# Feed-forward and second-attention weights copied to bf16 in DRAM during the first attention, and loaded from the copies

**Profiler page.** How to read it: one execution, slowest core, us unless ns; L and a number is a source line. 1 busy time by engine, 2 the same in 40 slices (tenths; PEclk the granted TensorE clock), 3 DMA queues, 4 the chain that set the end, 5 groups by cost and what they waited for, 6 DMA issues and landing times.

```text
span 4086.7 us, 63734 instructions; the slowest of 8 cores (4010.4 to 4086.7 us)
## 1 busy us (share of the span) xinstructions
PE 3544.2 (87%) x22022; PEld 1917.8 (47%) x22022; DVE 1696.3 (42%) x3340; ACT 1926.3 (47%) x2540; POOL 879.3 (22%) x932
## 2 busy tenths in 40 slices
PE   4789888988987487899873999999999999999996
PEld 2422222222222233344342677677776767776772
DVE  4322352452552505054735444344434433443445
ACT  3599989989898021231120333333333333333332
POOL 2300100100100100220011333343343334333430
PEclk9899999999999699999965999999999999999996
DMA  5299797695992367767561151525152332642214
GB/s 150 67 118 113 83 113 84 78 111 60 104 112 34 62 117 139 134 114 126 112 193 40 32 155 32 160 42 155 32 154 49 94 94 47 189 123 37 43 27 175
DMA packets 121430, 398.87 MB, mean 98 GB/s; under 512 B 66204, under 2 KB 66460, under 8 KB 97316
## 3 DMA queue, kind: packets, MB, share of 16 engines
q0 software_dynamic: 108528, 349.79, 49.9%
q1 hardware_dynamic: 12596, 45.02, 3.1%
HBM read 917.89 MB, written 163.32 MB: 265 GB/s over the span
## 4 chain that ended last, share of the span: by engine, by line
PE 66%; DMA 10%; DVE 9%; issue 6%; ACT 4%; another core or an unknown queue 4%; POOL 1%; DVEq 0%; ACTq 0%; POOLq 0%; SPq 0%
PE pD L987 12%; PE pG L962 11%; PE pU L967 11%; PE pO L650 9%; PE pQ L637 6%; PE pY L872 4%; PE pA L854 4%; ACT pTs L1063 3%; DMA wobuf<-woT 2%; DMA wibuf<-wiT 2%; DMA w1r<-w 2%; DMA xgb<-x3b,toku 2%; PE pq L597 1%; PE pS L664 1%
## 5 line engine op out<-in xcount | busy, mean ns | idle before, releaser
L1063 ACT ACTIVATE pTs<-pQ,cbias 128x1024 bf16<-128x1024 f32 x1024 | 1046.2, 1184 | 69.2 <-PE pQ L637 68.8
L962 PE MATMUL pG<-xgT,wE 128*128 128x256 bf16 x4992 | 661.2, 275 | 38.1 <-issue 23.9
L967 PE MATMUL pU<-xgT,wE 128*128 128x256 bf16 x4992 | 660.3, 274 | 21.5 <-issue 20.8
L650 PE MATMUL pO<-pTs,vv 128*128 128x512 bf16 x2048 | 631.8, 391 | 52.4 <-DVE osm L1396 51.9
L520 POOL DMA_INDIRECT wE<-wbf,widx x468 | 479.1, 1024 | 757.6 <-PE pU L967 606.8
L1770 DVE TENSOR_SCALAR resid<-pU,bsel 128x256 f32<-128x256 f32 x624 | 272.5, 478 | 773.7 <-remote 623.8
L1227 ACT ACTIVATE resid<-pG,bsel 128x256 f32<-128x256 f32 x624 | 261.7, 471 | 679.0 <-PE pU L967 411.8
L987 PE MATMUL pD<-wE,actT 128*128 128x512 bf16 x2496 | 545.1, 379 | 0.0
L962 PEld LDWEIGHTS pG<-xgT,wE 128*128 128x128 bf16 x4992 | 487.2, 99 | 120.0 <-issue 52.9
L967 PEld LDWEIGHTS pU<-xgT,wE 128*128 128x128 bf16 x4992 | 490.2, 98 | 91.5 <-issue 32.1
L637 PE MATMUL pQ<-qT,kT 64*128 64x512 bf16 x2048 | 407.3, 387 | 62.8 <-ACT pTs L1063 3.0
(11 more groups left out here) (372 smaller groups left out, 2671.6 us busy)
## 6 DMA issues: line engine op xcount, KB each, us to landing
wbf<-wexp POOLq DMA_DIRECT2D x96, 1024.0 KB, 122.1
wibuf<-wiT POOLq DMA_DIRECT2D x32, 1024.0 KB, 9.6
wobuf<-woT POOLq DMA_DIRECT2D x32, 1024.0 KB, 9.2
wE<-wbf POOLq DMA_DIRECT2D x12, 1024.0 KB
w1r<-w POOLq DMA_DIRECT2D x20, 512.0 KB, 9.7
resid<-xb SPq DMA_DIRECT2D x4, 2048.0 KB, 23.3
xst<-xb SPq DMA_DIRECT2D x4, 2048.0 KB, 27.5
yacc<-resid SPq DMA_DIRECT2D x16, 512.0 KB, 4.6
```

The lines of the kernel that those rows point to most:

```text
L650: mm = e.matmul(pO[:, hh * 512:(hh + 1) * 512], vv[:, o:o + 128], pTs[:, (x % 3) * 1024 + hh * 512:(x % 3) * 1024 + (hh + 1) * 512], start ...
L962: e.matmul(pG[g % 2][:, jj * 256:(jj + 1) * 256], wE[:, o:o + 128], xs[:, c8 * 256:(c8 + 1) * 256], start=(c8 == 0), stop=(c8 == 7), skip_ ...
L967: mm = e.matmul(pU[g % 2][:, jj * 256:(jj + 1) * 256], wE[:, o:o + 128], xs[:, c8 * 256:(c8 + 1) * 256], start=(c8 == 0), stop=(c8 == 7), ...
L1063: e.activation(out=pTs[:, (x % 3) * 1024:(x % 3 + 1) * 1024], in_=pQ[x % 2][:, 0:1024], func=AF.Exp, bias=cbias[:, 0:1], scale=0.125).then ...
```

**Timings so far.**

- time, median of 3: 4068.93 us
- profiled execution, its own time: 4088.28 us
- its span on the slowest core (core 1): 4086.7 us (cores 4010.4 to 4086.7)
- TensorE matmul busy: 3544.2 us, 87%
- ScalarE busy: 1926.3 us, 47%
- VectorE busy: 1696.3 us, 42%
- GpSimd's DMA queue: 349.79 MB, 49.9% of 16 engines' span
- DMA in the chain that ended last: 10%

**Computes.**

```python
# layer 0
x = _layernorm(x + _L0_attn_ref(x, ...))   # 16 query heads of 64, one shared K/V head, softmax over 4096 keys, then Wo and a layernorm
x = _layernorm(x + _L0_ffn_ref(x, ...))    # relu(x @ wi.T + wi_b + lora of the top-1 expert) @ wo.T + wo_b, width 4096
# layer 1
x = _layernorm(x + _L1_attn_ref(x, ...))   # attention of the last rows to a window of 32 x 32 key pairs, W_Q, W_K, W_Kp, W_V, W_O
x = _layernorm(x + _L1_ffn_ref(x, ...))    # 8 experts, top 4 per token, gate/up, swiglu, down
```

**Change tried.** Two more DRAM tensors in bf16 are declared, `wfb` for `wiT` and `woT` (16 pieces of 1 MB) and `w1c` for `w1` (20 pieces of 0.5 MB). At the start of the attention GpSimd queues the copies that fill them, ahead of the expert pieces. The expert pieces are spread anew: 3, 29, 29 and 29 in the four quarters, and the last 6 in the feed-forward, two in each of groups 0 to 2. The feed-forward's loads read the copies, after one wait for all 36.

```diff
+    wfb = nc.dram_tensor("wfb", [16 * 128, 4096], BF16, kind="Internal").ap()
+    w1c = nc.dram_tensor("w1c", [20 * 128, 2048], BF16, kind="Internal").ap()
...
             e.wait_ge(s["v_mm"], 8)
             e.dma_start(out=wo_sb[:], in_=io["wo"][:, :]).then_inc(s["dma_wo"], 16)
+
+            for i in range(16):
+                e.dma_start(out=wfb[i * 128:(i + 1) * 128, :], in_=io["wiT" if i < 8 else "woT"][i % 8, :, :]
+                            ).then_inc(s["dma_castf"], 16)
+            for i in range(20):
+                e.dma_start(out=w1c[i * 128:(i + 1) * 128, :], in_=io["w1"][i, :, :]).then_inc(s["dma_castf"], 16)
+
+            def cast_piece(i):
+                e.dma_start(out=wbf[i * 128:(i + 1) * 128, :], in_=io["wexp"][i * 128:(i + 1) * 128, :]
+                            ).then_inc(s["dma_cast"], 16)
+
             for qq in range(4):
                 if qq > 0:
                     e.wait_ge(s["pv_done"], 256 * qq)
-                for i in range(24 * qq, 24 * qq + 24):
-                    e.dma_start(out=wbf[i * 128:(i + 1) * 128, :], in_=io["wexp"][i * 128:(i + 1) * 128, :]
-                                ).then_inc(s["dma_cast"], 16)
+                for i in range(0 if qq == 0 else 29 * qq - 26, 29 * qq + 3):
+                    cast_piece(i)
...
                 e.dma_start(out=wibuf[:, (gid % 2) * 4096:(gid % 2 + 1) * 4096],
-                            in_=io["wiT"][gid % 8, :, :]).then_inc(s[f"dma_wi{gid % 2}"], 16)
+                            in_=wfb[(gid % 8) * 128:(gid % 8 + 1) * 128, :]).then_inc(s[f"dma_wi{gid % 2}"], 16)
...
                 e.dma_start(out=wobuf[:, (fid % 2) * 4096:(fid % 2 + 1) * 4096],
-                            in_=io["woT"][fid % 8, :, :]).then_inc(s[f"dma_fo{fid % 2}"], 16)
+                            in_=wfb[(8 + fid % 8) * 128:(9 + fid % 8) * 128, :]).then_inc(s[f"dma_fo{fid % 2}"], 16)
...
-                e.dma_start(out=w1r[:, (k % 2) * 2048:(k % 2 + 1) * 2048], in_=io["w1"][k, :, :]
+                e.dma_start(out=w1r[:, (k % 2) * 2048:(k % 2 + 1) * 2048], in_=w1c[k * 128:(k + 1) * 128, :]
                             ).then_inc(s["dma_w1b" if k % 2 else "dma_w1a"], 16)
 
+            e.wait_ge(s["dma_castf"], 16 * 36)
             load_wi(0)
...
                 for q in range(8):
                     if 8 * n + q + 2 < 32:
                         load_fo(8 * n + q + 2)
+                    if n < 3 and q % 4 == 1:
+                        cast_piece(90 + 2 * n + q // 4)
```

More of the change, by code:

```diff
@@ L49 @@
     "dma_xg0", "dma_xg1", "xg_tr", "xgT_ready", "gu_mm", "g_evac", "sig_done", "u_evac", "act_ready",
-    "bsel_ready", "dn0_mm", "dn_piece", "osb_ready", "dma_y", "dma_yt0", "dma_yt1", "dma_yt2", "dma_yt3", "dma_bw", "dma_bs", "dma_rb", "dma_rw", "dma_cast",
+    "bsel_ready", "dn0_mm", "dn_piece", "osb_ready", "dma_y", "dma_yt0", "dma_yt1", "dma_yt2", "dma_yt3", "dma_bw", "dma_bs", "dma_rb", "dma_rw", "dma_cast", "dma_castf",
     "x2_root", "x2_app", "x3_root", "out_ready", "dma_out", "zero_ready",
```

**After the run.** Change in run time: -1.5%.

The ratio of the changed kernel's time to the time before is 0.9854, with a 95% interval of 0.9806 to 0.9901. That is 59 us of 4069 us, by the interval 40 to 79 us. The two quickest runs took 4012.02 and 4013.08 us, where the quickest before took 4060.78 us.

A forecast was written before the change was run, and what follows sets the result against it. The prediction took TensorE, waiting 80.6 us for weights, as the feed-forward's busiest engine and ScalarE as the attention's bound. It summed 70 - 15 = 55 us, plus perhaps 5 us from the clock: 4069 - 60 = 4009 us, between 3982 and 4045.

The forecast's parts named there:

- That an uncast piece takes about 6 us: Feed-forward weight loads: about 5 us plus a start's latency, under the seven to nine microseconds TensorE needs per piece.
- That 70 us of waits go: Feed-forward: of TensorE's 80.6 us of waits for wibuf, wobuf and w1r, 70 us are removed.
- That the copies in the attention are free: Attention: 26 MB more of copies cost nothing, as ScalarE is busy 295 of 310 us and the queue drains in time.
- That the six expert copies in the feed-forward cost 15 us: Feed-forward queue: three copies behind a group's fourth wobuf load delay the next load 9.7 us, costing about 5 us each.
- That the clock gives back 5 us: Granted clock: perhaps 5 us gained, as it drops less often when TensorE waits less.
- The way to the other side: Feed-forward: uncast loads stay at 9.6 us, no wait goes, six copies cost 9.7 us each, giving 4127 us.

**Why the prediction was right, and which of its steps was not.**

**What the change is worth, and from where.** The prediction was 4009 us, 60 us less; the measured ratio of 0.9854 is 59 us less, with an interval of 40 to 79 us. The mechanism was the forecast one; that the total came so close is partly luck, as the steps below show. The main cause is that weight pieces of the feed-forward are read as 1 MB of bf16 in place of 2 MB of float32, and land before TensorE needs them. On core 1 TensorE's waits for them fell from 80.6 to 15.6 us, and the whole feed-forward stage, as a mean of the eight cores, from 663.2 to 599.0 us. With the copies all made but the loads put back to float32, the stage took 680.1 us: the gain went whole. With only the second attention's weights put back it took 610.2 us, with only the feed-forward's own weights put back 666.7 us (these three on one chip), so those two streams (wiT and woT) carry 68 of the 81 us between 599.0 and 680.1.

**That an uncast piece takes about 6 us: right.** It landed in 5.3 us (wibuf) and 6.3 us (wobuf). The step took it from the rate of a stretch where bf16 pieces were loaded (223 GB/s), not from what the cast costs, and that was the sound way. The kernel before showed the same thing already: 117 GB/s, counted by the bytes written, while only float32 loads ran, are 234 GB/s read, so the reads ran at nearly one rate in both. Transfers measured one at a time give the reason: on core 3, 8.5 us for 2 MB of float32, with the cast or without it, and 5.0 us for 1 MB of bf16. The extra 1 MB read costs 8.5 - 5.0 = 3.5 us there and 2.3 to 3.5 us over the eight cores, by estimate 300 to 460 GB/s per core. The Trainium skill, "DMA: Bandwidth & Descriptors", section "Specifications", states an HBM limit of about 358 GB/s per core. The estimate lies below that on cores 0, 3, 5 and 6 and above it on the other four, so the limit isn't seen in these transfers. The same page lists 6.15 us for 1 MB from HBM, measured, under "Bandwidth"; here the same size landed in 5.0 to 5.6 us, start included, and the measurement decides.

**That 70 us of waits go: about right.** 65 us did. The rest, mostly waits for the second attention's pieces (11.2 us), stayed. In TensorE's idle time 57 us came out, since among others the waits for VectorE's additions grew, on core 1 from 4.8 to 10.9 us and on the eight cores from 3.3 to 7.5 us to 10.5 to 14.7 us. Most of that is one wait of 8.1 to 8.8 us in the last group: TensorE has finished the first half, and VectorE is still at a layer norm of the second attention, until 1983.8 us on core 1. With the float32 loads put back no such wait was longer than 2.1 us.

**That the copies in the attention are free: right.** The first feed-forward matmul came at 1415.6 us after 1414.4 us, with the DMA engines 99 to 100% busy for 900 us of attention. ScalarE's exponentials set the pace there (295 of 310 us busy before and after), and the copies from DRAM to DRAM didn't slow them. The step spoke of 26 MB more in the attention. It was 20 MB, as 6 MB of expert copies left it; the sum doesn't hang on that. This holds only as long as the queue ends in time: with six more copies in it, two of eight cores began the feed-forward at 1430 and 1431 us in place of 1413 to 1422 us on the other six.

**That the six expert copies in the feed-forward cost 15 us: wrong, this is the step that failed.** With the six moved into the attention the stage took 598.4 us in place of 599.0 us, so they cost 0.6 us (across two chips), and TensorE's waits for wobuf fell by no more than 3.4 us, from 3.7 to 0.3 us in the mean of the eight cores. The step took three of the copies to push the next load back by a copy's full 9.7 us, and that by 5 us more than TensorE can spare. It overlooked when that load is started and what TensorE does at that very place. GpSimd's issues in the first group of the changed kernel (start, duration):

```profile
1503.70 0.53 POOL L390 DMA_DIRECT2D wobuf<-wfb  x1 [7.69 <-PE pY L887]
1504.40 0.51 POOL L366 DMA_DIRECT2D wbf<-wexp  x1 [0.18 <-issue]
1511.49 0.56 POOL L390 DMA_DIRECT2D wobuf<-wfb  x1 [6.57 <-PE pY L887]
```

the chain that ended last in the same stretch:

```profile
1511.38 6.91 PE pY L887 x32
1518.28 0.98 PE pY L898 x4
...
1519.36 2.50 DVE resid L1447 x4
1521.85 0.14 issue
1521.99 1.24 PE pY L887 x5
```

and TensorE's first matmuls with the piece, in order of time:

```profile
1520.50 0.66 PE L887 MATMUL pY<-wobuf,interT 128*128 128x512 bf16 x2 [1.25 <-DMA wobuf<-wfb]
...
1521.39 0.38 PE L887 MATMUL pY<-wobuf,interT 128*128 128x512 bf16 x1 [0.22 <-DVE resid L1447]
...
1521.99 1.24 PE L887 MATMUL pY<-wobuf,interT 128*128 128x512 bf16 x5 [0.22 <-DVE resid L1447]
```

The load behind the copy can't start before its buffer is free, 7.1 us after the copy (1511.49 - 1504.40), and lands at about 1520.5 us, 9.0 us after its start. That is some 3 us later than the usual 6.3, not 9.7. And it is the first piece of the second half, where TensorE adds the bias and then waits for VectorE to empty the four PSUM tiles, its accumulators, of the first half; the last of them is free at 1521.99 us. TensorE waits 1.25 us for the load, but the chain runs through VectorE: the copy and the load overlap a wait that is there anyway. In this group TensorE waited for wobuf twice, 2.3 us in all:

```profile
PE pY L887 <- DMA wobuf<-wfb: 2.3, 2, 1.3
```

The cost is not a property of the copies but of the room in the queue. With the float32 loads the same six copies cost 22 us (680.1 against 658.2 us without them, also across two chips), and TensorE's wait for wobuf in the first group was about six times as long, 13.5 us:

```profile
PE pY L887 <- DMA wobuf<-woT: 13.5, 5, 5.1
```

**That the clock gives back 5 us: too little.** On core 1 the granted clock of the stage rose from 0.94 to 0.96, and TensorE's busy time for the same matmuls fell by 15 us. With the loads put back to float32 it was 0.93 and the busy time 588.65 us. So the clock's term of 5 us was 10 us too small, and the copies' term of 15 us was 14 us too large. Both errors made the forecast gain too small, and the 13 us by which the idle time fell short of the 70 us stood against them: on core 1 the stage gained 72 us, on the mean core 64 us, where 60 us were forecast. So the steps missed by 10 to 14 us each and the total by about 1 us.

**The way to the other side.** It supposed that the uncast loads stay at 9.6 us because the reads of eight cores limit them. The reads do limit them, but it is the number of bytes, and that was halved. What one core would reach with the other seven idle, no run shows.

**What stays open.** With the long loads and no copies in the feed-forward the stage was 658.2 us, 5 us less than before the change; these are different chips, and the cause of the 5 us is open. The whole-time ratios of two variants (0.9814 with wiT and woT loaded as before, 0.9673 with all copies in the attention) are larger gains than their feed-forward stages explain. On that chip the kernel before took 4121.64 to 4182.66 us, with core 7 ending 59 to 122 us after the longest of cores 0 to 5. Why that core was long, and why the variants were not held up there as much, is open.

**What to carry to other kernels.**

When a weight is read from DRAM with a cast in the load, each read pays for the wide source; a copy to the narrow type, made in a stage where the DMA engines have slack and another engine sets the pace, turned here 9 to 10 us a piece into 5 to 6 us. It paid most for the feed-forward's weights, each read four times, but also for the second attention's, which are read once (11 us), as the wide read moved to where there was slack. It pays where the piece's load was longer than its use, and the stage's waits for these tiles are the bound of the gain, plus what the clock gives back. Before pricing extra transfers in a queue, look at when the load behind them is really wanted, and at how full the queue will be after the change: six copies cost 22 us between slow loads and under 1 us between quick ones.

**What the runs showed of the hardware.**

- A transfer with a cast took the time of the bytes that it reads: on core 3 8.5 us for 2 MB to 1 MB, 8.5 us for 2 MB to 2 MB, 5.2 us for 1 MB to 0.5 MB, 5.0 us for 1 MB to 1 MB, and on the other cores the first two lay within 0.2 us of each other and the last two within 0.3. That the cast is done by transfers started from GpSimd is in the Trainium skill, "DMA: Bandwidth & Descriptors", section "Rules for kernel authors"; all of these were started from there.
- From the first load of expert pieces to the end, code which the change doesn't touch, the cores of one execution took 1933.9 to 2066.0 us (float32 loads, no copies in the feed-forward). The slowest core, core 3, shows two idle groups before the expert matmuls that the quickest, core 5, doesn't show:

```profile
PE pG L975 <- issue: 41.9, 61, 2.3
PE pU L980 <- issue: 35.3, 61, 1.2
```

  These are 77 us. Cores 0 to 2 show 25 to 57 us of the same, cores 4 to 7 none. Core 3's clock in the blocks was 0.97 to 0.98, core 5's 0.98 to 0.99. What holds the issue back is open; the 132 us between these cores are more than this change moves, which is why the stage length was the better yardstick.
